# A float32 attention layer on eight cores: heads 0 and 1 projected together, value pairs in two banks, last weights loaded behind the moves

## The chip, the cores and the metric

The kernel runs on all 8 cores of one Trainium2 chip. Each core takes two of the 16 batch elements and does the same work on them, with its own copy of the weights; no core talks to another. The metric is the device time in microseconds of the slowest core, the median of several runs.

## What is computed

```python
def _L0_conv_ref(x, w_qkv, b_qkv, w_proj, b_proj):      # x: (16, 512, 32, 32)
    xr = x.reshape(B, C, S).transpose(0, 2, 1)          # C = 512, S = 1024
    qkv = (xr @ w_qkv + b_qkv).reshape(B, S, 8, 3 * d_k)   # d_k = 64
    q, k, v = jnp.split(qkv, 3, axis=-1)
    attn = jnp.einsum('bihd,bjhd->bijh', q, k) * scale
    attn = jax.nn.softmax(attn, axis=2)
    out = jnp.einsum('bijh,bjhd->bihd', attn, v).reshape(B, S, 512)
    out = out @ w_proj + b_proj
    return out.transpose(0, 2, 1).reshape(B, C, H, W) + x
```

## The kernel before

All matmuls run in a rounded float32 form, so each operand is split into a high part (rounded, made by ScalarE) and a low part (the rest, made by VectorE or GpSimd), and each product is three matmuls: high by high, high by low, low by high. `TERMS` lists these three for each of the four blocks of 128 channels, so a projection of one head's q and k for one half of the 1024 positions is 12 matmuls of 128x512 (`project_qk`), and a pair of value tiles for four heads is 24 matmuls of 128x256 (`project_v`, `first_v`).

The order of the work is written out by hand for each engine: a prologue and then a loop over two batch elements with 64 units each (`body`, 8 heads by 8 units). In unit U TensorE makes two score tiles (keys by 512 queries, L632 and L634), one tile of scores for a maximum (`first_scores`, L530, tile U + 6, two matmuls), a share of a projection (`B.group`), and the weighted values of unit U - 1 (L550, L552). ScalarE makes the exponentials twice (L827 plain, L830 rounded), GpSimd the low part of the probabilities (L1099), VectorE the sum of the probabilities (L908, L911) and the maximum (L914). The maxima are moved by SyncE's queue into a row of `q2` (`move_max`, L313), so that they enter the scores as one more product.

The prologue, where the change lies, goes like this in before. Every DMA is issued by SyncE, in program order.

- Loads: half of the weights of head pair 0 (`load_w(0, ...)`), blocks of x (`load_x_first`, eight chunks of 128x512, one half of the positions n = 0 or 1 of a block k each), the other half, the bias of q and k for all 8 heads (`bqk`, L371), the weights of head pairs 1 and 2 (768 KB each), and, when the low parts of x for n = 0 are made, those of pair 3, which go where x was staged.
- ScalarE makes the high parts of the weights of pair 0 and of x, evicts head 0 (`qk_high`, L746), makes the high parts of the weights of pairs 1, 2 and 3, then waits for the moves of head 0 and four score tiles, evicts head 1, and then the four value pairs (`v_high`, L750).
- The low part of x is made by VectorE for n = 0 and by GpSimd for n = 1 (L1077). GpSimd then makes the low parts of the value weights of pairs 0 and 1 (L1082) and of the q and k weights of pairs 1 to 3 (L1069).
- TensorE: 18 small matmuls, 24 of head 0, 12 of head 1's first half, score tiles 0 and 1 (`early_scores`, which takes its operands from `qk_h` before any move), 12 of head 1's second half, tiles 2 and 3, value pairs 0 and 1, tile 4, value pair 2, tile 5, value pair 3.
- VectorE: two copies of head 0 for the early tiles (L952, L953), its low parts (`qk_low`, L892), the maxima of tiles 0 to 3, the low parts of head 1, and then low parts of value pairs (`v_low`, L899) and the maxima of tiles 4 and 5 in turn.
- When both low parts of a head are there, SyncE issues its five moves of 256 KB within the on-chip memory (`move_head`, L306). `moved[0]` counts head 0's, `moved[1]` head 1's. The moves of head 1 are the first thing SyncE does in unit 0. Score tiles 4 to 7 need `moved[0]`, score tile 8 (in unit 2) is the first that needs `moved[1]`.

Of the eight banks of PSUM, `v_banks` gives those of the four value pairs, `qk_banks` those of the two heads, and `s1_banks` the two double banks in which the first score tiles alternate. `l_done` counts the low parts of heads, `h_done` the high parts, `vh_done` and `vl_done` those of values, `max_done` the maxima.

## Time and profile before

| | us |
|---|---|
| median of 3 runs | 513.25 (512.41 to 513.26) |
| the profiled execution | 511.82 |
| its span on the slowest core, first to last instruction | 509.9 |
| spans of the 8 cores | 508.0 to 509.9 |
| TensorE matmul busy | 495.9 (97%) |
| VectorE busy | 434.7 (85%) |
| ScalarE busy | 373.8 (73%) |
| GpSimd busy | 372.8 (73%) |

The page adds busy times up over the whole span. A timeline lists instructions in order of time, and a bracket at its end says how long the engine was idle before and what released it. The ends of matmuls are modelled, so the pace of TensorE is read from the starts. The granted TensorE clock is 1.00 in all of the first 64 us.

### The profile page before, as it was taken

How to read it: one execution, taken by the hardware profiler on the slowest of the kernel's cores; microseconds unless marked ns; L12 is line 12 of the kernel's file. 1: busy time of each engine (PE TensorE's matmuls, PEld its weight loads, DVE VectorE, ACT ScalarE, POOL GpSimd, SP SyncE). 2: the span in 40 equal slices, each digit the busy share in tenths (PEclk: the TensorE clock that was granted, in tenths of full speed). 3: DMA queues.
4: the chain of work that ended last, by engine and by line, in shares of the span. 5: the costliest groups of instructions: out<-in, count | busy, mean ns of one | idle time of the engine just before them, and what ended most of it. 6: DMA issues, size and time to landing. Idle time of an engine off the chain costs nothing.

```text
span 509.9 us, 7654 instructions; the slowest of 8 cores (508.0 to 509.9 us)
## 1 busy us (share of the span) xinstructions
PE 495.9 (97%) x2322; PEld 401.8 (79%) x2322; DVE 434.7 (85%) x579; ACT 373.8 (73%) x701; POOL 372.8 (73%) x294
## 2 busy tenths in 40 slices
PE   6999999999999998999999999999999999999996
PEld 5687767888888776888888888889888888777775
DVE  2658998989899999999889978889988998999864
ACT  4527877788787889877878667777777878888830
POOL 4827786879767899889677776777766886799850
PEclk9999999999999999999999999999999999999999
DMA  8966571505151373605156461635225261732215
GB/s 218 250 138 197 179 195 24 124 13 126 21 125 21 80 150 89 139 15 134 43 126 170 106 158 34 140 79 125 64 67 121 53 145 40 158 104 64 63 52 166
DMA packets 48503, 55.05 MB, mean 108 GB/s; under 512 B 28847, under 2 KB 30895, under 8 KB 48206
## 3 DMA queue, kind: packets, MB, share of 16 engines
q1 hardware_dynamic: 48462, 54.55, 42.8%
q8 instruction: 19, 0.31, 0.3%
q14 instruction: 22, 0.18, 0.2%
HBM read 20.91 MB, written 8.52 MB: 58 GB/s over the span
## 4 chain that ended last, share of the span: by engine, by line
PE 81%; DVE 6%; ACT 4%; issue 4%; DMA 3%; SPq 1%; POOL 1%; ACTq 0%; DVEq 0%; POOLq 0%
PE ps_g L503 18%; PE ps_o L550 10%; PE ps_o L552 10%; PE st_all L632 10%; PE st_all L634 10%; PE s L530 10%; PE ps_g L519 7%; DVE acc L911 2%; DMA rinv<-x_in 1%; DMA k<-qk_l 1%; PE st_all L536 1%; ACT p_hl L830 1%; PE st_all L537 1%; ACT p L827 1%; PE st_all L503 1%
## 5 line engine op out<-in xcount | busy, mean ns | idle before, releaser
L1099 POOL TENSOR_TENSOR p_hl<-p,p_hl 128x512 fp32r<-128x512 f32 x256 | 327.1, 1301 | 108.2 <-ACT p_hl L830 108.1
L827 ACT ACTIVATE p<-st_all 128x512 f32<-128x512 f32 x256 | 154.1, 602 | 80.7 <-PE st_all L634 67.2
L914 DVE TENSOR_REDUCE nm<-s 128x1 fp32r<-128x1024 f32 x125 | 152.3, 1218 | 28.3 <-PE s L530 26.0
L911 DVE TENSOR_TENSOR acc<-acc,p 128x512 f32<-128x512 f32 x224 | 155.0, 692 | 9.3 <-ACT p_hl L830 1.9
L830 ACT ACTIVATE p_hl<-st_all 128x512 fp32r<-128x512 f32 x256 | 154.9, 605 | 0.0
L550 PE MATMUL ps_o<-p_hl,v_hl 128*128 128x512 f32 x256 | 100.7, 393 | 0.5 <-POOL p_hl L1099 0.5
L632 PE MATMUL st_all<-q,k 128*128 128x512 f32 x256 | 100.0, 391 | 0.2 <-issue 0.2
L552 PE MATMUL ps_o<-p_hl,v_hl 128*128 128x512 f32 x256 | 100.0, 391 | 0.0
L634 PE MATMUL st_all<-q,k 128*128 128x512 f32 x256 | 99.9, 390 | 0.0
L530 PE MATMUL s<-k,q 128*128 128x512 f32 x246 | 76.9, 394 | 2.3 <-DVE nm L914 2.2
L550 PEld LDWEIGHTS ps_o<-p_hl,v_hl 128*128 128x128 f32 x256 | 48.1, 188 | 16.3 <-issue 3.6
L632 PEld LDWEIGHTS st_all<-q,k 128*128 128x128 f32 x256 | 48.1, 188 | 10.7 <-issue 0.6
L634 PEld LDWEIGHTS st_all<-q,k 128*128 128x128 f32 x256 | 48.1, 188 | 9.9
L530 PEld LDWEIGHTS s<-k,q 128*128 128x128 f32 x246 | 44.9, 188 | 14.0 <-DVE nm L914 4.5
L552 PEld LDWEIGHTS ps_o<-p_hl,v_hl 128*128 128x128 f32 x256 | 48.1, 188 | 9.5
L503 PE MATMUL ps_g<-x_h,wq_pair 128*128 128x512 f32 x136 | 46.9, 389 | 0.0
L519 PE MATMUL ps_g<-wv,x_h 128*128 128x256 f32 x144 | 29.0, 283 | 1.2 <-DVE qk_l L892 0.8
L503 PEld LDWEIGHTS ps_g<-x_h,wq_pair 128*128 128x128 f32 x136 | 25.5, 188 | 5.3
L892 DVE SCALAR_TENSOR_TENSOR qk_l<-ps_g,bqk,qk_h 128x512 fp32r<-128x512 f32 x29 | 21.6, 745 | 6.6 <-ACT qk_h L746 6.6
L503 PE MATMUL ps_g<-x_l,wq_pair 128*128 128x512 f32 x68 | 26.5, 389 | 0.0
L1063 POOL TENSOR_TENSOR o<-tmp,rinv 128x512 f32<-128x512 f32 x16 | 22.6, 1410 | 5.2 <-DVE rinv L1040 3.9
L519 PEld LDWEIGHTS ps_g<-wv,x_h 128*128 128x128 f32 x144 | 23.6, 190 | 2.7 <-DVE qk_l L892 1.2
(155 smaller groups left out, 652.0 us busy)
## 6 DMA issues: line engine op xcount, KB each, us to landing
k<-qk_h SPq DMA_DIRECT2D x32, 256.0 KB, 4.3
ring_all<-x_in SPq DMA_DIRECT2D x16, 256.0 KB, 4.2
q<-qk_h SPq DMA_DIRECT2D x16, 256.0 KB, 3.8
q<-qk_l SPq DMA_DIRECT2D x16, 256.0 KB, 4.8
k<-qk_l SPq DMA_DIRECT2D x16, 256.0 KB, 5.0
q<-q SPq DMA_DIRECT2D x31, 128.0 KB, 4.9
rinv<-rinv_d SPq DMA_DIRECT2D x31, 128.0 KB, 2.9
wq_pair<-wq_d SPq DMA_DIRECT2D x6, 512.0 KB, 4.8
```

Source lines behind the costliest of these rows:

```text
L503: mm = nc.tensor.matmul(bank, left(i, k), right(j, k), start=e == 0, stop=e == NT - 1)
L519: mm = nc.tensor.matmul(bank[:, tile * 4 * D:(tile + 1) * 4 * D], xs[j][:, k, at:at + P], weights[:, i, k, :], start=e == 0, stop=e == NT - 1)
L530: mm = nc.tensor.matmul(bank[:, cols(n)], q1[head % 2][:, it * P:(it + 1) * P], k1[head % 2][:, cols(n)], start=True, stop=True)
L550: nc.tensor.matmul(ps_o[:], values, p_h[:, slot, :], start=pair == 0 and e == 0, stop=False)
L552: mm = nc.tensor.matmul(ps_o[:], values, p_l[:, slot, :], start=False, stop=pair == 3 and e == 1)
L632: nc.tensor.matmul(st[slot % RING][:], k1[i][:, keys], q1[i][:, cols(n)], start=True, stop=False)
L634: nc.tensor.matmul(st[slot % RING][:], k2[i][:, keys], q2[:, cols(n)], start=False, stop=True).then_inc(st_done, 1)
L827: nc.scalar.activation(p[:, to, :], st[slot % RING][:], ACT.Exp, scale=SCALE)
L830: nc.scalar.activation(p_h[:, to, :], st[slot % RING][:], ACT.Exp, scale=SCALE).then_inc(st_free, 1)
L911: nc.vector.tensor_tensor(acc[:], acc[:], probs, ALU.add).then_inc(acc_done, 1)
L914: nc.vector.tensor_reduce(nm[:, it:it + 1], bank, AXX, ALU.max, negate=True).then_inc(max_done, 1)
L1099: nc.gpsimd.tensor_tensor(p_l[:, to, :], p[:, to, :], p_h[:, to, :].bitcast(f32), ALU.subtract).then_inc(pl_done, 1)
```

## The change

- TensorE projects heads 0 and 1 together: for each block of x, the three matmuls of head 0 for n = 0, of head 0 for n = 1, of head 1 for n = 0, of head 1 for n = 1.
- Value pair 0 comes between score tiles 1 and 2, pairs 1 and 2 behind tile 3, pair 3 between tiles 4 and 5. The four pairs use two banks in turn, and tiles 4 and 5 the same double bank.
- ScalarE evicts head 1 after value pair 2, and makes the high parts of the weights of pair 3 after value pair 3 instead of before.
- VectorE has the order of maxima and low parts that goes with it, and makes the low part of the last chunk of x, which GpSimd made.
- SyncE loads the weights of pair 3 after the moves of head 0 have landed and the first four rows of maxima are issued, and the bias of heads 2 to 7 in unit 1.

```diff
-        v_banks = [ps_o, acc, ps_g, ps_o]
+        v_banks = [ps_o, acc, ps_o, acc]
...
-            sp.dma_start(bqk[:], bq[0:P, :], allow_slow_non_contiguous=True).then_inc(bqk_loaded, 16)
+            sp.dma_start(bqk[:, 0:2], bq[0:P, 0:2], allow_slow_non_contiguous=True).then_inc(bqk_loaded, 16)
             for j in (1, 2):
                 load_w(j, ALL_K, w_loaded[j])
-
-            sp.wait_ge(x_low_first[0], KT)
-            load_w(3, ALL_K, w_loaded[3])
 
             sp.wait_ge(l_done, 2)
             move_head(0)
...
                 move_max(it)
+            sp.wait_ge(moved[0], 16 * MOVES)
+            sp.wait_ge(x_low_first[0], KT)
+            load_w(3, ALL_K, w_loaded[3])
...
                     if U == 1 and B.first:
+                        sp.dma_start(bqk[:, 2:HEADS], bq[0:P, 2:HEADS], allow_slow_non_contiguous=True
+                                     ).then_inc(bqk_loaded, 16)
...
+                        elif j and k == KT - 1 and n == 1:
+                            pe.wait_ge(x_low_end, 1)
...
-
-            project_qk(qk_banks[2], 0, 1, 0, range(NT)).then_inc(qk_done, 1)
+                for n in range(NH):
+                    mm = project_qk(qk_banks[2 + n], 0, 1, n, range(k * NT // KT, (k + 1) * NT // KT))
+                    if k == KT - 1:
+                        mm.then_inc(qk_done, 1)
+
             pe.wait_ge(k_copied, 1)
             pe.wait_ge(q_copied, 1)
             pe.wait_ge(h_done, NH)
             early_scores(0)
             early_scores(1)
-            project_qk(qk_banks[3], 0, 1, 1, range(NT)).then_inc(qk_done, 1)
+            for j in range(2):
+                pe.wait_ge(wv_low[j], 1)
+            pe.wait_ge(l_done, 1)
+            first_v(0)
             for it in range(2, EARLY):
                 pe.wait_ge(max_done, it - 1)
                 early_scores(it)
-
-            for j in range(2):
-                pe.wait_ge(wv_low[j], 1)
-            for pair in range(2):
-                pe.wait_ge(l_done, pair + 1)
-                first_v(pair)
+            pe.wait_ge(l_done, 2)
+            first_v(1)
+            pe.wait_ge(vl_done, 1)
+            first_v(2)
             pe.wait_ge(moved[0], 16 * MOVES)
-            for it in range(EARLY, MAX0):
-                pe.wait_ge(max_done, it - 1)
-                first_scores(0, it, s1_banks[it % 2]).then_inc(s1_done, 1)
-                if it == EARLY:
-                    pe.wait_ge(l_done, 3)
-                else:
-                    pe.wait_ge(vl_done, 1)
-                first_v(it - 2)
+            pe.wait_ge(max_done, EARLY)
+            first_scores(0, EARLY, s1).then_inc(s1_done, 1)
+            pe.wait_ge(vl_done, 2)
+            first_v(3)
+            pe.wait_ge(max_done, EARLY + 1)
+            first_scores(0, EARLY + 1, s1).then_inc(s1_done, 1)
 
             pe.wait_ge(l_done, QK0)
-            pe.wait_ge(max_done, MAX0)
             pe.wait_ge(ready, 1)
...
-            for j in (2, 3):
-                act.wait_ge(w_loaded[j], 16)
-                w_high_qk(j, ALL_K)
-                w_high_v(j)
-
-            act.wait_ge(moved[0], 16 * MOVES)
-            act.wait_ge(s1_done, EARLY)
-            for n in range(NH):
-                act.wait_ge(qk_done, n + 3)
-                qk_high(1, n, qk_banks[n + 2])
+            act.wait_ge(w_loaded[2], 16)
+            w_high_qk(2, ALL_K)
+            w_high_v(2)
+
             for i in range(V0):
+                if i == V0 - 1:
+                    act.wait_ge(moved[0], 16 * MOVES)
+                    act.wait_ge(s1_done, EARLY)
+                    for n in range(NH):
+                        act.wait_ge(qk_done, n + 3)
+                        qk_high(1, n, qk_banks[n + 2])
                 act.wait_ge(v_done, i + 1)
                 v_high(i, v_banks[i])
+            act.wait_ge(w_loaded[3], 16)
+            w_high_qk(3, ALL_K)
+            w_high_v(3)
...
-            for it in range(EARLY):
+            for it in range(2):
                 dve.wait_ge(s1_done, it + 1)
                 maximum(it, s1_banks[it % 2])
+            dve.wait_ge(vh_done, 1)
+            v_low(0, v_banks[0])
+            for it in range(2, EARLY):
+                dve.wait_ge(s1_done, it + 1)
+                maximum(it, s1_banks[it % 2])
+            for i in range(1, 3):
+                dve.wait_ge(vh_done, i + 1)
+                v_low(i, v_banks[i])
+            dve.wait_ge(s1_done, EARLY + 1)
+            maximum(EARLY, s1[:])
             for n in range(NH):
                 dve.wait_ge(h_done, n + 3)
                 qk_low(1, n, qk_banks[n + 2])
-            for i in range(V0):
-                dve.wait_ge(vh_done, i + 1)
-                v_low(i, v_banks[i])
-                if EARLY + i < MAX0:
-                    dve.wait_ge(s1_done, EARLY + i + 1)
-                    maximum(EARLY + i, s1_banks[i % 2])
+            dve.wait_ge(s1_done, EARLY + 2)
+            maximum(EARLY + 1, s1[:])
+            dve.wait_ge(vh_done, 4)
+            v_low(3, v_banks[3])
             dve.wait_ge(vl_done, V0)
```

Left out are the two places where VectorE makes the low part of the last chunk of x and GpSimd stops one chunk earlier, and ScalarE's wait for the second bias load in unit 3.

## Rows read from the trace of the kernel before

**Rows 1.** The page, part 4: shares of the chain that ended last, by engine
```profile
PE 81%; DVE 6%; ACT 4%; issue 4%; DMA 3%; SPq 1%; POOL 1%; ACTq 0%; DVEq 0%; POOLq 0%
```

**Rows 2.** The chain to 60 us, in order of time: start, us, what
```profile
22.98 7.23 DMA k<-qk_l
```

**Rows 3.** Timeline of TensorE: start, us, line, out<-in, count, idle before and releaser
```profile
13.33 0.40 PE L503 MATMUL ps_o<-x_h,wq_pair 128*128 128x512 f32 x1
...
16.76 0.40 PE L503 MATMUL acc<-x_h,wq_pair 128*128 128x512 f32 x1
...
19.54 0.39 PE L503 MATMUL ps_g<-x_h,wq_pair 128*128 128x512 f32 x1
...
23.47 0.49 PE L560 MATMUL s<-q,qk_h 64*128 64x512 f32 x1
...
24.14 0.39 PE L519 MATMUL ps_o<-wv,x_h 128*128 128x256 f32 x1
...
34.74 0.63 PE L530 MATMUL st_all<-k,q 128*128 128x512 f32 x2
...
38.07 0.40 PE L632 MATMUL st_all<-q,k 128*128 128x512 f32 x1
...
42.56 0.50 PE L550 MATMUL ps_o<-p_hl,v_hl 128*128 128x512 f32 x1 [0.36 <-POOL p_hl L1099]
...
44.05 0.62 PE L530 MATMUL s<-k,q 128*128 128x512 f32 x2
```

**Rows 4.** Timeline of ScalarE
```profile
17.20 0.69 ACT L746 ACTIVATE qk_h<-acc,bqk 128x512 fp32r<-128x512 f32 x1 [0.47 <-PE acc L503]
...
20.32 1.06 ACT L775 ACTIVATE wp_l<-o 128x1024 fp32r<-128x1024 f32 x1 [0.96 <-DMA o<-w_qkv_in]
...
38.27 0.60 ACT L750 ACTIVATE v_hl<-ps_o 128x512 fp32r<-128x512 f32 x1 [2.73 <-PE ps_o L519]
38.82 0.60 ACT L827 ACTIVATE p<-st_all 128x512 f32<-128x512 f32 x1
```

**Rows 5.** Timeline of VectorE
```profile
16.84 1.05 DVE L952 CAST q<-qk_h 64x512 fp32r<-64x512 f32 x1 [1.83 <-ACT qk_h L746]
17.92 0.42 DVE L953 CAST q<-qk_h 64x512 fp32r<-64x512 f32 x1
...
31.62 0.74 DVE L892 SCALAR_TENSOR_TENSOR qk_l<-st_all,bqk,qk_h 128x512 fp32r<-128x512 f32 x1
32.28 0.68 DVE L899 TENSOR_TENSOR v_hl<-ps_o,v_hl 128x512 fp32r<-128x512 f32 x1
32.88 1.22 DVE L914 TENSOR_REDUCE nm<-s 128x1 fp32r<-128x1024 f32 x1
```

**Rows 6.** Timeline of GpSimd
```profile
16.33 1.28 POOL L1082 TENSOR_TENSOR wv<-p,wv 128x512 fp32r<-128x512 f32 x1
18.49 1.30 POOL L1082 TENSOR_TENSOR wv<-o,wv 128x512 fp32r<-128x512 f32 x1 [0.88 <-ACT wv L779]
...
21.53 2.38 POOL L1069 TENSOR_TENSOR wp_h<-o,wp_h 128x1024 fp32r<-128x1024 f32 x1
...
39.98 7.53 POOL L1099 TENSOR_TENSOR p_hl<-p,p_hl 128x512 fp32r<-128x512 f32 x6 [11.36 <-ACT p_hl L830]
```

**Rows 7.** Timeline of SyncE's queue: issues
```profile
19.82 0.55 SPq L306 DMA_DIRECT2D k<-qk_h  x1
...
32.40 0.50 SPq L306 DMA_DIRECT2D k<-qk_h  x1
...
35.32 0.59 SPq L306 DMA_DIRECT2D k<-qk_l  x1
...
43.55 0.54 SPq L313 DMA_DIRECT2D q<-nm  x1
```

**Rows 8.** DMA issues from 32 to 36.5 us: KB each, us to landing
```profile
k<-qk_l SPq DMA_DIRECT2D x1, 256.0 KB, 5.0
```

**Rows 9.** Line L342, the loads of the weights of q, k and v: landing
```profile
DMA to landing us min/median/max: 4.9/9.6/10.3
```

More of the change, by code:

```diff
@@ L228, in attention_kernel @@
         x_low_first = [sem(f"x_low_first{n}") for n in range(NH)]
+        x_low_end = sem("x_low_end")
         k_copied = sem("k_copied")
@@ L833, in body @@
                         head, n = divmod(i, 2)
+                        if B.first and i == 4:
+                            act.wait_ge(bqk_loaded, 32)
                         act.wait_ge(qk_done, at(16, i + 1))
@@ L948, in _ @@
                                             ALU.subtract).then_inc(x_low_first[0], 1)
+            k = KT - 1
+            dve.wait_ge(x_high, 2 * k + 2)
+            nc.vector.tensor_tensor(xs[1][:, k, cols(1)], x_stage[k + KT], xs[0][:, k, cols(1)].bitcast(f32),
+                                    ALU.subtract).then_inc(x_low_end, 1)
             dve.wait_ge(bqk_loaded, 16)
@@ L1074, in _ @@
                 nc.gpsimd.memset(k2[i][0:D, :].bitcast(f32), 0.0)
-            for k in range(KT):
+            for k in range(KT - 1):
                 pool.wait_ge(x_high, 2 * k + 2)
```

## The prediction

> **What bounds the kernel now.** Three views, in this order. The page's shares of the chain of work that ended last: TensorE holds 81%, VectorE 6%, ScalarE 4%, DMA 3% [rows 1]. So the kernel is a dense TensorE stream, and only what delays TensorE at the start, at the seam between the batches or at the end can be won. Second, the chain in the first 60 us: it goes through the moves of head 0, whose last one is issued at 22.98 and lands 7.23 us later, later through ScalarE, whose first exponential comes at 38.82 [rows 2, 4]. Third, TensorE's timeline [rows 3], from the second block of x to unit 2 of the loop. The reader is to see there that the prologue is dense but for small gaps, that the loop begins at 38.07, that in unit 0 and 1 TensorE waits for others (42.56 is marked with 0.36 us for GpSimd), and that tile 8 follows without a gap. The change touches the prologue alone, so I carry it forward to one event: score tile 8, the first of head 1, at 44.05 in before [rows 3]. Behind it stands the same dense stream in both kernels, so what this tile loses or gains, I let the end lose or gain.
>
> **The projections of head 0 and 1 by block of x.** Nothing is added or removed: 48 matmuls in both. Twelve of them are issued by 13.33 in before, at a slower pace; from then on one takes 0.231 us (16.76 to 19.54 is twelve of them) [rows 3]. The slow twelve are the same number in the new order (all of block 0, whose inputs are there), so the 13th is again at 13.33. Block 1 onwards finds its inputs older than before, so the small waits for the last low parts of x go (0.3 to 0.5 us), and with them the reason for moving the last low part from GpSimd to VectorE: it costs VectorE one subtraction in a stretch where it waits anyway, and nobody is late for it. The 48th matmul starts at 13.33 + 35 x 0.231 = 21.42 and TensorE is free at 21.65.
> The price is that head 0 is ready later. Its second half ends with the 42nd matmul, started at 13.33 + 29 x 0.231 = 20.03. In before the last one started at 16.76 and ScalarE copied it at 17.20 [rows 3, 4]; so now ScalarE starts at 20.47, 3.27 us later. Behind it on ScalarE stands the value weight of pair 1, which GpSimd takes up 1.29 us after that copy and needs 1.30 us for [rows 4, 6]: 20.47 + 1.29 + 1.30 = 23.06, and the first value pair waits for it. VectorE makes head 0's two copies and two low parts. In before the first copy took 1.05 us at 16.84, the second 0.42 at 17.92 [rows 5]; during the first GpSimd ran a subtraction, 1.28 us from 16.33 on; during the second it was idle [rows 6]. I take 0.42 for both, since GpSimd now has nothing to do between the value weight of pair 0 and 21.8. First half copied by ScalarE at 19.79, its high part ready at 20.58, the copies to 21.45, the low parts (0.66 apart, 0.74 long [rows 5]) to 22.9.
> The Trainium skill (SBUF — State Buffer, "Who interferes with whom") says that a VectorE copy in its two-port mode and a GpSimd instruction exclude each other, the second blocking until the first ends; the trace's 1.05 beside 0.42 agrees. By the slow figure the moves would start 0.63 later, and the slack of the last weights, below, would be used up. That changes no term of the sum.
>
> **The moves of head 0, and the last weights behind them.** They start at 22.95. The second set of moves in before ran with nothing beside it: first issue 32.40, last issue 35.32, landing 5.0 after [rows 7, 8], so 7.9 us together. Against that, head 0's in before took 10.4 (19.82 to 22.98 + 7.23 [rows 2, 7]), as 768 KB of weights shared the queue. So the wait of the moves falls by 2.5 us, but they start 3.1 later: landed at 30.9, against 30.2. That matters little, because their users are later now: score tile 4 at 32.5.
> The last weights are issued at 30.9. SyncE waits there for the moves; behind it in its queue stands only what needs head 1, at 36.5 (below), so the wait itself costs nothing. Their landing is bounded by 4.9 and 10.3 us, the shortest and the longest of the loads of this line [rows 9]; the long ones were issued into a full queue. Alone, 768 KB should take less than the 1280 KB that need 7.9 us. I take 5.1: landed at 36.0. ScalarE wants them at 36.65. Cover 0.6 us, and past it every 0.1 us costs 0.1.
>
> **Values, scores and maxima in the new order.** A value pair is 24 matmuls and 2.9 us (34.74 to 38.07 less a score tile of two matmuls, 0.46), two early score tiles 0.67 (23.47 to 24.14) [rows 3].
> TensorE: early tiles 0 and 1 at 21.65 to 22.33; wait for the value weight, 23.1; values 0 to 26.05; early tiles 2 and 3 to 26.7; values 1 to 29.65; values 2 to 32.55; tile 4 to 33.0; values 3 to 35.9; tile 5 to 36.4. No other wait binds: the first maximum ends at 24.1, value pair 0 is evicted by 27.5 and pair 1 by 31.1, the fourth maximum ends at 29.9, the fifth at 35.2. Two banks for four pairs and one score bank for tiles 4 and 5 cost nothing there. The gap of 0.8 us at 22.3 replaces the gap of 0.8 that before has ahead of its third pair.
> VectorE: value pair 2 is free for ScalarE at 32.75 (0.20 after TensorE, as at 38.07 and 38.27), for VectorE 0.63 later; then low part 0.60, maximum 1.22, first low part of head 1 0.66, second 0.74 [rows 4, 5]: 32.75 + 0.63 + 0.60 + 1.22 + 0.66 + 0.74 = 36.6. This is when the loop may begin, against 38.07: 1.5 us won on TensorE.
> It doesn't keep it. ScalarE evicts pair 3 at 36.1, takes the high part of the last weights at 36.65, and GpSimd starts on their low part 1.21 later (20.32 and 21.53 in before) and needs 2.38 [rows 4, 6]: 36.65 + 1.21 + 2.38 = 40.25. In before GpSimd was idle by then and took its first probabilities at 39.98 [rows 6]. ScalarE's first exponential comes at 38.1 instead of 38.82, but the first weighted values wait for GpSimd: unit 1 ends 0.25 us later than in before, at 42.8 for the matmul of 42.56.
> Then score tile 8. It needs the moves of head 1. They were issued at 32.40, now when both low parts are there: 36.6. With 7.9 us, landed at 44.5. The tile would be due at 44.05 + 0.25 = 44.3, so it waits 0.2 more: 44.5, a loss of 0.45 us. That is the sum: the 1.5 us of the early start are all spent in waits of unit 0 and 1, then +0.25 for GpSimd and +0.2 for the moves.
>
> **SyncE's queue in unit 0 to 2** runs up to 4.15 us later than in before. The rest of the bias for q and k is one DMA more there (0.6 us of issue). The last row of maxima that unit 4 needs, issued at 43.55 in before, is then issued at about 46 (part of the 4.15 had been spent waiting for maxima). A unit here is 16 wide matmuls, 16 x 0.231 = 3.7 us, and tile 8 comes behind four of them, so unit 4 begins at 44.05 + 7.4 - 0.9 = 50.5 [rows 3, 7]: it has over 4 us, and I cost it at nothing. Without that cover every microsecond of it would cost one. The smaller first bias load costs nothing either: its first user is now 3 us later.
>
> **Rivals.**
> 1. *The early start is kept.* The chain after 38 us runs over ScalarE and VectorE, not over GpSimd, and ScalarE's first exponential is 0.7 us earlier. If GpSimd's split of the weights is out of the way and head 1's moves land about 1.5 us earlier than I work out, TensorE's 1.5 us reach the end: 513.25 - 1.5 = 511.75. Against it: the row of GpSimd with 2.38 us, and the regular 7.9 us.
> 2. *Head 1's moves are late* (slower). If they take the 10.4 us that head 0's took when something shared the queue, tile 8 comes at 36.6 + 10.4 = 47.0, 2.95 us after 44.05: 516.2. It decides from a landing later than 44.3. For it: they start only 0.6 us after the weights landed by my estimate, and the queue is then followed by bias and stores. Against it: nothing else of size is in flight by the sum.
> 3. *The change doesn't do what it says*: the moves of head 0 are no shorter without the weights, because they themselves fill the queue. Then they land at 22.95 + 10.4 = 33.35, the weights at 38.45, and ScalarE, whose exponentials stand behind them, is 1.8 us late; GpSimd ends at 38.45 + 3.56 = 42.0 and its first probabilities are 2.05 us later than in before: 515.3. Against it: the 7.9 us of the second set.
>
> **How the numbers follow.** The profiled execution took 511.82 us (span 509.9); with +0.45 it would take 512.3. It lies 1.43 below the median 513.25, more than the runs shown spread over (512.41 to 513.26), so I take the difference alone and add it to the median: 513.7. What can be told from no change is 0.2%, 1.03 us. My case (512.5 to 514.3) gets 0.62, rival 1 0.11, rival 2 0.14, rival 3 0.09, and 0.04 goes to my own sum being off upwards by over 0.6 us. So faster 0.11, same 0.62, slower 0.27. The range reaches from 512.0 to 515.5: it leaves out most of rival 1 and of rival 2.
>
> **What the profile after would show.** Right: 48 dense projections to 21.6; a gap near 22.3 ended by GpSimd's low value weight; head 0's moves issued near 22.95 and landed near 30.9; the last weights landed at 36; the loop begun at 36.5; GpSimd busy with the weights from 37.9 to 40.2; score tile 8 at 44.5 with a wait for the DMA of head 1. Wrong, if tile 8 stands before 43.5 or after 45.2, if ScalarE is seen waiting for the last weights, or if the pace up to 13.33 differs.

## The result: 0.37% slower, and the profile after

The changed kernel takes 1.0037 times as long as the kernel before, with a 95% interval of 1.0022 to 1.0051: 513.25 us become 515.15. In some executions two or four cores of a die run at a clock of 0.94 or less as a mean and the time is 528 us or more (3 of the 10 of the changed kernel here, none of the 10 of before); those are left out of the ratios, and where too few others remain, a median over the undisturbed dies stands in place of the ratio. The other seven runs of the changed kernel took 514.0 to 515.9 us in two groups, four up to 514.3 and three from 515.7. Their median is 514.27, that of the ten runs of before 513.09, so the plain medians are only 1.2 us apart. The profiled execution is the longest of them, 515.9 us, with a span of 513.9 us on core 1 against 509.9 on core 5 in before. So the trace shows more than the usual loss: its slowest core is 4 us longer, the ratio gives 1.9. The kernel is slower, clear of 0.2%, where the forecast had "same" as the likeliest case.

The page of the changed kernel, parts 2 and 4, the clock row and the chain by engine, the latter beside [rows 1]:

```profile
PEclk9997999999999999999999999999999999999999
...
PE 81%; DVE 5%; DMA 5%; issue 3%; ACT 3%; SPq 1%; POOL 1%; ACTq 0%; DVEq 0%; POOLq 0%
```

In the fourth slice (38.5 to 51.4 us) the granted clock is no longer full. Nothing like it is in the trace of before. The chain has 5% of DMA instead of 3%.

The chain in the first 60 us of core 1, in order of time, beside [rows 2]:

```profile
26.33 6.18 DMA k<-qk_l
32.53 6.65 DMA ring_all<-w_qkv_in
39.21 1.06 ACT os_hl L781
40.27 0.07 issue
40.34 2.36 POOL os_hl L1092
42.70 1.23 POOL p_hl L1122
```

This is the loss of this core in six rows: the moves of head 0, then the load of the last weights that waits for them, then ScalarE's high part of them, GpSimd's low part, and only then the first low part of the probabilities. In before no load or split of the last weights is on the chain at this place; there it goes from the moves of head 0 at 30.23 through head 1 and the values to ScalarE's first exponential at 38.82.

TensorE's timeline of core 1, beside [rows 3]:

```profile
13.29 0.39 PE L506 MATMUL ps_o<-x_h,wq_pair 128*128 128x512 f32 x1
...
21.26 0.39 PE L506 MATMUL st_all<-x_h,wq_pair 128*128 128x512 f32 x1
...
23.00 0.36 PE L522 MATMUL ps_o<-wv,x_h 128*128 128x256 f32 x1 [0.69 <-POOL wv L1105]
...
32.56 0.74 PE L533 MATMUL s<-k,q 128*128 128x512 f32 x2
...
36.56 0.50 PE L638 MATMUL st_all<-q,k 128*128 128x512 f32 x1
...
41.81 0.50 PE L638 MATMUL st_all<-q,k 128*128 128x512 f32 x1 [2.66 <-ACT p_hl L839]
...
44.07 0.76 PE L553 MATMUL ps_o<-p_hl,v_hl 128*128 128x512 f32 x1 [1.06 <-POOL p_hl L1122]
...
47.94 1.05 PE L533 MATMUL s<-k,q 128*128 128x512 f32 x2
```

Up to 36.56 this is the forecast, to 0.2 us. Then come a wait of 2.66 us for ScalarE and one of 1.06 for GpSimd, and score tile 8 stands at 47.94; on this core it was at 43.30 in before. From 44.07 on a matmul takes 0.43 us instead of 0.23.

ScalarE and GpSimd of core 1, beside [rows 4] and [rows 6]:

```profile
39.21 1.06 ACT L781 ACTIVATE os_hl<-ring_all 128x1024 fp32r<-128x1024 f32 x1 [2.40 <-DMA ring_all<-w_qkv_in]
40.17 0.61 ACT L785 ACTIVATE os_hl<-ring_all 128x512 fp32r<-128x512 f32 x1
40.69 0.58 ACT L836 ACTIVATE p<-st_all 128x512 f32<-128x512 f32 x1
```

```profile
40.34 2.36 POOL L1092 TENSOR_TENSOR os_hl<-ring_all,os_hl 128x1024 fp32r<-128x1024 f32 x1 [10.97 <-ACT os_hl L781]
42.66 4.96 POOL L1122 TENSOR_TENSOR p_hl<-p,p_hl 128x512 fp32r<-128x512 f32 x4
```

SyncE's queue of core 1, beside [rows 7]:

```profile
22.85 0.55 SPq L307 DMA_DIRECT2D k<-qk_h  x1
...
26.33 0.68 SPq L307 DMA_DIRECT2D k<-qk_l  x1
...
32.53 0.38 SPq L343 DMA_DIRECT2D ring_all<-w_qkv_in  x1
36.54 0.49 SPq L307 DMA_DIRECT2D k<-qk_h  x1
```

The granted clock of core 1 in stretches of 2 us (the columns are busy time of TensorE, its weight loads, VectorE, ScalarE, GpSimd, then clock, DMA share and GB/s):

```profile
42.00:44.00 2.00, 1.01 (x4) 0.48 (x3) 1.44 (x2) 2.00 (x5) 2.00 (x3) 0.93 0.99 199
44.00:46.00 2.00, 1.93 (x4) 1.20 (x5) 1.57 (x3) 0.68 (x2) 2.00 (x2) 0.50 0.39 10
46.00:48.00 2.00, 2.00 (x7) 1.52 (x6) 0.00 (x0) 0.68 (x2) 1.62 (x2) 0.50 0.43 31
48.00:50.00 2.00, 2.00 (x6) 1.59 (x5) 0.91 (x1) 1.39 (x3) 1.52 (x2) 0.50 1.03 410
```

It is at half, the lower of the two levels (1.2 GHz), from 43.7 to 50.6 us. Just before, TensorE had waited 2.66 and 1.06 us.

The eight cores differ:

| core | last weights: issued, ScalarE starts on them | clock 40 to 50 us | tile 8, after (before) | span, after (before) |
|---|---|---|---|---|
| 0 | 32.16, 36.95 | 0.83 | 44.99 (44.25) | 510.7 (509.4) |
| 1 | 32.53, 39.21 | 0.69 | 47.94 (43.30) | 513.9 (508.5) |
| 2 | 32.97, 37.67 | 1.00 | 45.39 (43.17) | 510.8 (508.9) |
| 3 | 32.96, 39.41 | 0.66 | 48.15 (43.20) | 512.6 (509.5) |
| 4 | 34.27, 38.86 | 0.83 | 46.80 (42.52) | 512.6 (508.0) |
| 5 | 32.23, 36.76 | 0.83 | 45.20 (44.05) | 510.6 (509.9) |
| 6 | 32.38, 37.79 | 1.00 | 45.30 (43.18) | 510.5 (508.7) |
| 7 | 32.25, 36.90 | 0.83 | 44.97 (43.11) | 511.6 (508.9) |

Where the clock held (cores 2 and 6) tile 8 is 2.1 to 2.2 us later and the span 1.8 to 1.9 longer. Where the weights were latest (1 and 3), the wait was longest, the clock fell for 6.8 us, and the span is 3.1 to 5.4 longer. Cores 0, 4, 5 and 7 had the weights within 0.3 us of when ScalarE wanted them and lost their clock all the same, for 3.4 us. Core 4 was late by another way: its score tile 4 stands at 34.29 against 32.56 on core 1, so everything behind it is late too.

What the clock costs can be read inside this one trace. From the start of ScalarE on the last weights to score tile 9, one unit behind tile 8, it is 11.5 and 11.1 us on cores 2 and 6, which kept the clock, and 12.4 to 13.6 on the six that lost it: 1 to 2 us more. The start of the loop is hardly earlier: over the eight cores it is at 36.2 to 38.2 us, the median 36.75, where before has 36.5 to 38.3, the median 37.2.

### The profile page after: what moved, and what is told of

Read it like the earlier page. It is cut to its first block, busy times and chain, and to the rows that moved or that the text cites. A ratio compares the mean times of both kernels' runs of the same rounds, so it can differ in the third digit from the quotient of the medians.

```text
span 513.9 us, 7656 instructions; the slowest of 8 cores (510.5 to 513.9 us)
## 1 busy us (share of the span) xinstructions
PE 498.6 (97%) x2322; PEld 404.0 (79%) x2322; DVE 434.0 (84%) x580; ACT 373.3 (73%) x701; POOL 372.1 (72%) x293
## 4 chain that ended last, share of the span: by engine, by line
PE 81%; DVE 5%; DMA 5%; issue 3%; ACT 3%; SPq 1%; POOL 1%; ACTq 0%; DVEq 0%; POOLq 0%
PE ps_g L506 19%; PE ps_o L553 10%; PE ps_o L555 10%; PE st_all L638 10%; PE st_all L640 10%; PE s L533 9%; PE ps_g L522 6%; DMA k<-qk_l 2%; DVE acc L922 2%; PE st_all L506 2%; PE st_all L539 1%; DMA ring_all<-w_qkv_in 1%; PE st_all L540 1%; SPq L307 1%; DMA ring_all<-x_in 1%
## 5 line engine op out<-in xcount | busy, mean ns | idle before, releaser
L638 PEld LDWEIGHTS st_all<-q,k 128*128 128x128 f32 x256 | 48.4, 189 | 13.6 <-ACT p_hl L839 3.1
L522 PE MATMUL ps_g<-wv,x_h 128*128 128x256 f32 x128 | 25.9, 283 | 0.4 <-DVE x_l L1023 0.4
L932 DVE TENSOR_TENSOR tmp<-ps_o,tmp 64x512 f32<-64x512 f32 x32 | 21.9, 685 | 2.7 <-ACT tmp L764 2.2
L919 DVE COPY acc<-p 128x512 f32<-128x512 f32 x32 | 21.9, 685 | 2.2 <-ACT p_hl L839 1.8
## 6 DMA issues: line engine op xcount, KB each, us to landing
wq_pair<-wq_d SPq DMA_DIRECT2D x6, 512.0 KB, 4.4
```

The costliest lines, as they stand in the source:

```text
L522: mm = nc.tensor.matmul(bank[:, tile * 4 * D:(tile + 1) * 4 * D], xs[j][:, k, at:at + P], weights[:, i, k, :], start=e == 0, stop=e == NT - 1)
L638: nc.tensor.matmul(st[slot % RING][:], k1[i][:, keys], q1[i][:, cols(n)], start=True, stop=False)
```

## The experiments

Theory A: the last weights land late, starve ScalarE, GpSimd and then TensorE, whose clock falls as a consequence. B: the clock is the larger part of the price. C: head 1's moves set the time, whatever the weights do. All edits are to the changed kernel unless it says otherwise. The ratios are to the kernel before on the same chip.

**w3_early.** The load back at its old place.

```diff
             for j in (1, 2):
                 load_w(j, ALL_K, w_loaded[j])
+            sp.wait_ge(x_low_first[0], KT)
+            load_w(3, ALL_K, w_loaded[3])
...
-            sp.wait_ge(moved[0], 16 * MOVES)
-            sp.wait_ge(x_low_first[0], KT)
-            load_w(3, ALL_K, w_loaded[3])
```

> The changed kernel, with the load of the weights of pair 3 back at its old place, ahead of the moves of head 0; its high and low parts stay where the change has them, behind value pair 3. Theory A (the late landing of these weights starves ScalarE, then GpSimd, then TensorE, and TensorE's clock falls): ScalarE no longer waits for the load, GpSimd still has the low part from about 37.9 to 40.3, head 0's moves land at about 32.5 to 33, score tile 8 comes at 44.5 to 45; the ratio to the kernel before falls from 1.0037 to about 1.001 to 1.002. Theory B (what counts is the clock, and it falls even where ScalarE didn't wait): the clock falls on most cores all the same, ratio 1.003. Theory C (head 1's moves set tile 8, whatever the weights do): tile 8 marked with a wait for a DMA at 44.5 to 45.4, ratio 1.002.

One run alone can be set beside the kernel before, 512.85 us against a median of 512.43. Over the undisturbed dies the median is 509.95 us (7 dies), in before 509.35 (46 dies). That is +0.6 us, or 0.12%. Where the load was issued on core 1 (SyncE's queue) and how long it took (DMA issues from 14 to 17 us):

```profile
15.21 0.37 SPq L343 DMA_DIRECT2D ring_all<-w_qkv_in  x1
```

```profile
ring_all<-w_qkv_in SPq DMA_DIRECT2D x1, 768.0 KB, 7.0
```

It landed at 22.2, and head 0's first move was issued at 23.86. On the eight cores it was issued at 15.2 to 15.6 and took 5.9 to 7.3 us, and the moves began at 22.1 to 24.1. So once the joint projection has made head 0 three microseconds later, the last weights at their old place are all but out of the queue when the moves begin, and there is nothing left to get out of their way. The moves took 9.1 us on core 0 (22.14 to 25.87 + 5.4), about as long as in the changed kernel. TensorE of core 1:

```profile
42.46 0.47 PE L553 MATMUL ps_o<-p_hl,v_hl 128*128 128x512 f32 x1 [0.78 <-POOL p_hl L1122]
...
43.60 0.50 PE L553 MATMUL ps_o<-p_hl,v_hl 128*128 128x512 f32 x1 [0.44 <-POOL p_hl L1122]
...
45.53 0.72 PE L533 MATMUL s<-k,q 128*128 128x512 f32 x2 [0.27 <-DMA k<-qk_l]
```

No wait for the weights, small waits for GpSimd in unit 1, and tile 8 behind the moves of head 1 (0.27 to 0.33 us on four of the eight cores): the two terms of the forecast. The clock stays at 1.00 on cores 1 to 5. Cores 6 and 7 are at 0.81 from about 19 us on. Core 0 loses the clock after GpSimd's waits of 0.78 and 0.44 us alone (0.83 as a mean from 40 to 50 us), so the fall does not need the late weights. From ScalarE's start on the weights to tile 9 it is 12.8 us on core 0 and 11.6 to 11.8 on cores 1 to 5. Theory A holds for the wait for ScalarE, and C is the next bound behind it.

**w3_right_behind.** The load issued behind the moves, without the wait for their landing.

```diff
             sp.wait_ge(l_done, 2)
             move_head(0)
+            sp.wait_ge(x_low_first[0], KT)
+            load_w(3, ALL_K, w_loaded[3])
...
-            sp.wait_ge(moved[0], 16 * MOVES)
-            sp.wait_ge(x_low_first[0], KT)
-            load_w(3, ALL_K, w_loaded[3])
```

> The changed kernel, with the load of the weights of pair 3 issued right behind the five moves of head 0, without waiting for them to land. The wait for their landing put the issue at 32.2 to 34.3 on the eight cores. Theory A: the weights land by about 35, ScalarE doesn't wait on any core, the moves of head 0 land no later than now, since the load is behind them in the queue; ratio about 1.001. Theory B: clock falls on the cores where TensorE still waits for GpSimd, ratio 1.002 to 1.003. Theory C: no change, 1.0037.

1.0012 (0.9999 to 1.0024). Without the wait the load is issued at 26.2 to 27.9 instead of 32.2 to 34.3; the moves ahead of it landed 8.3 to 8.7 us after their first issue on seven cores and 10.3 on one, in the changed kernel after 9.2 to 9.9. On that one core TensorE waited 0.50 us for them at tile 4. ScalarE waits for the weights on no core. Tile 8 of core 2 is at 44.75, with 0.30 us for head 1's moves. So the wait in SyncE's queue protected next to nothing. It would be two thirds of the loss if the 1.0037 of the other chip held here; the changed kernel itself was not run on this one. Over undisturbed dies this run is 1.0 us above the kernel before (16 dies), w3_early 0.6, the next run 0.8 (17 dies).

**filler.** Seven matmuls whose result nobody reads, in the waits of unit 1.

```diff
+            def filler(count):
+                for _ in range(count):
+                    nc.tensor.matmul(ps_g[:], ones[:], xs[0][:, 0, 0:HALF], start=True, stop=True)
...
                     for e in range(2):
+                        if U == 1 and B.first and e == 1:
+                            filler(4)
...
+                    if U == 1 and B.first:
+                        filler(3)
                     if not values_first and B.on(unit := U - 1, UNITS):
                         weighted_values(B, unit)
```

> The changed kernel, with 7 matmuls of 128x512 added in unit 1 whose result nobody reads, 4 ahead of the wait for ScalarE and 3 ahead of the weighted values that wait for GpSimd: 1.6 us of TensorE work inside waits of 0.5 to 2.7 and 1.5 us. Theory B (the fall of the granted clock is what costs most): the granted clock stays at 1.00 in 44 to 50 us and the ratio falls to about 1.001 although work is added. Theory A: the waits stay, the fill doesn't matter or costs up to 0.5 us where the waits are shorter: 1.004 to 1.005.

1.0012 (1.0000 to 1.0023), with more work on TensorE. ScalarE starts on the weights at 35.9 to 38.8, having waited for them up to 1.39 us; in the changed kernel it is 36.8 to 39.4 and up to 2.40. So the weights are late here too, but on no core as late as on cores 1 and 3 there. Core 4, the slowest here, ScalarE and then TensorE:

```profile
38.84 1.06 ACT L789 ACTIVATE os_hl<-ring_all 128x1024 fp32r<-128x1024 f32 x1 [1.39 <-DMA ring_all<-w_qkv_in]
```

```profile
39.66 1.09 PE L564 MATMUL ps_g<-x_h,ones 128*128 128x512 f32 x4
41.45 0.50 PE L644 MATMUL st_all<-q,k 128*128 128x512 f32 x1 [0.70 <-ACT p_hl L847]
...
42.50 0.86 PE L564 MATMUL ps_g<-x_h,ones 128*128 128x512 f32 x3
43.76 0.47 PE L553 MATMUL ps_o<-p_hl,v_hl 128*128 128x512 f32 x1 [0.40 <-POOL p_hl L1130]
...
46.39 0.61 PE L533 MATMUL s<-k,q 128*128 128x512 f32 x2
```

The granted clock of the same core from 44 to 50 us:

```profile
44.00:50.00 6.00, 5.56 (x24) 4.26 (x24) 4.12 (x5) 2.62 (x6) 5.84 (x5) 1.00 0.50 80
```

On all eight cores it stays at 1.00 from 40 to 50 us; in the changed kernel it does on two. Core 4 starts on the weights at the same time in both kernels (38.84 and 38.86) and has tile 8 at 46.39 and 46.80, and its span is 511.2 against 512.6. In 44 to 50 us it starts 24 matmuls where the same core of the changed kernel starts 17, and tile 9 stands at 50.02 instead of 51.66. From ScalarE's start on the weights to tile 9 it is 11.2 to 11.7 us on all eight cores, as on the two cores of the changed kernel that kept their clock. Theory B holds, in that the fall of the clock is a large part of the price. Its share is less sure: 1.0037 - 1.0012 would be 1.3 of the 1.9 us, but the two ratios are of different chips, the weights were less late here, and the intervals (1.0022 to 1.0051, 1.0000 to 1.0023) touch.

**w3_split_in_loop.** High and low parts of the last weights in units 2 to 5.

```diff
-            act.wait_ge(w_loaded[3], 16)
-            w_high_qk(3, ALL_K)
-            w_high_v(3)
...
+                    if U == 2 and B.first:
+                        act.wait_ge(w_loaded[3], 16)
+                        w_high_qk(3, ALL_K)
+                    if U == 3 and B.first:
+                        w_high_v(3)
...
-            for j in range(1, PAIRS):
+            for j in range(1, PAIRS - 1):
                 w_low_qk(j)
...
+                    if U == 3 and B.first:
+                        w_low_qk(3)
...
-    W_LATE = {2: 2, 3: 3}
-    W_STORE = {2: 1, 4: 2, 5: 3}
+    W_LATE = {2: 2, 5: 3}
+    W_STORE = {2: 1, 4: 2, 7: 3}
...
-                    if U == 6 and B.first:
+                    if U == 8 and B.first:
                         store_wv()
```

> The changed kernel, with the high and low parts of the weights of pair 3 made in units 2 to 5 of the loop instead of ahead of it (ScalarE in units 2 and 3, GpSimd in unit 3, VectorE in unit 5; the two stores that need them move to units 7 and 8). Theory A: ScalarE's first exponential comes at about 37.0, GpSimd's first low part at about 38.3, TensorE has no wait over 0.5 us in unit 1 and keeps its clock; tile 8 then waits for the moves of head 1 alone. Ratio 1.000 if head 1's moves land at 44.5 (theory C is then what is left), 0.998 if they don't bind. If instead the ratio stays at 1.003 to 1.004, the weights are not the cause.

Slower than the change itself: the undisturbed dies are at 515.4 us (7 dies), 6 us above the kernel before. TensorE of core 0:

```profile
44.81 0.73 PE L533 MATMUL s<-k,q 128*128 128x512 f32 x2 [1.46 <-DMA k<-qk_l]
...
81.23 0.57 PE L638 MATMUL st_all<-q,k 128*128 128x512 f32 x1 [3.44 <-issue]
```

Up to tile 8 it does what it should: the waits for ScalarE and GpSimd in unit 1 give way to one of 1.46 us for head 1's moves, at 44.81. That is theory C's number to 0.3 us. But near 81 us a new wait of 3.44 us appears and the granted clock is 0.84 from 76 to 84 us. Neither is in the changed kernel, whose stores stand elsewhere in SyncE's queue; here head 2's moves were issued at 63.02 and the maxima behind them until 73. That the moved stores caused the wait is likely and not shown. The edit changed another path with it, so its total says nothing about the weights.

**weights_all_as_before.** A fourth theory, D, comes in here: with the weights out of the way the moves of head 1 set score tile 8, so mending GpSimd's part alone gains nothing. The edit: load, high and low part of the last weights all where the kernel before has them.

```diff
             act.wait_ge(w_loaded[2], 16)
             w_high_qk(2, ALL_K)
             w_high_v(2)
+            act.wait_ge(w_loaded[3], 16)
+            w_high_qk(3, ALL_K)
+            w_high_v(3)
...
-            act.wait_ge(w_loaded[3], 16)
-            w_high_qk(3, ALL_K)
-            w_high_v(3)
```

with the load as in w3_early.

> The changed kernel, with load, high part and low part of the weights of pair 3 all where the kernel before has them (load ahead of head 0's moves, high part ahead of the value pairs). What is left of the change is the order of projections, values and scores. Theory D (the term I had for GpSimd is real: its low part of these weights costs 0.25 us and more in unit 1, and what remains is head 1's moves): GpSimd is idle before unit 0, the waits of TensorE for it in unit 1 go, the clock holds, and tile 8 stands at 44.4 to 45, marked with a wait for the DMA of head 1; ratio 1.000 to 1.001. Theory E (the new order itself is worth its 1.5 us once the weights are out of the way, and the moves don't bind): tile 8 at 43, ratio 0.998.

This run and the three that follow are of another chip and read from cores 4 to 7 alone. Their median in the kernel before is 509.15 us (11 runs); here it is 510.9 (7 runs). TensorE of core 5:

```profile
38.37 0.74 PE L533 MATMUL s<-k,q 128*128 128x512 f32 x2 [0.26 <-DVE nm L925]
40.50 0.73 PE L533 MATMUL s<-k,q 128*128 128x512 f32 x2 [0.46 <-DVE nm L925]
44.86 0.73 PE L533 MATMUL s<-k,q 128*128 128x512 f32 x2 [1.67 <-DMA k<-qk_l]
```

GpSimd's waits are gone, and the whole of them, and more, comes back as 1.67 us for head 1's moves: tile 8 at 44.86, as theory D has it (45.38 to 46.78 on the other three cores, whose tile 4 is 0.5 to 1.9 us later too). That the total is 1.75 us above the kernel before has a further reason, which the same core shows from 20 to 31 us:

```profile
20.00:31.00 11.00, 10.57 (x71) 9.10 (x70) 7.69 (x10) 5.85 (x9) 10.08 (x6) 0.81 0.53 121
```

A granted clock of 0.81, here from 19.6 to 34.7 us; all four of these cores have it in all four experiments of this chip, from 18 to 20 us on until 33 to 35. In the kernel before these cores have a mean clock of 1.000. A value pair takes 3.2 us there instead of 2.9. No trace of the kernel before was taken on this chip. I had not expected this fall; it comes back below.

**head1_low_first.** As the last one, and the low parts of head 1 ahead of a maximum.

```diff
-            dve.wait_ge(s1_done, EARLY + 1)
-            maximum(EARLY, s1[:])
             for n in range(NH):
                 dve.wait_ge(h_done, n + 3)
                 qk_low(1, n, qk_banks[n + 2])
+            dve.wait_ge(s1_done, EARLY + 1)
+            maximum(EARLY, s1[:])
```

> As weights_all_as_before, and VectorE makes the two low parts of head 1 ahead of the maximum of score tile 4 instead of behind it. Head 1's moves can then be issued about 1.1 to 1.2 us sooner (35.4 instead of 36.6), while tile 5 waits for the maximum, 0.6 us more on TensorE. Theory D (head 1's moves set tile 8): tile 8 comes 0.8 to 1.2 us sooner than in weights_all_as_before, ratio 0.998. Theory E: no change or 0.6 us slower.

Cores 4 to 7: 509.7 us (8 runs), 1.2 less than weights_all_as_before and 0.55 more than the kernel before. The wait for head 1's moves is gone (core 5):

```profile
37.61 0.73 PE L533 MATMUL s<-k,q 128*128 128x512 f32 x2 [0.36 <-DVE nm L925]
...
44.42 0.72 PE L533 MATMUL s<-k,q 128*128 128x512 f32 x2
```

On this core everything from the projections on is 0.7 us later than in the last experiment (tile 4 at 33.58 against 32.89), so tile 8 at 44.42 instead of 44.86 is a gain of 1.1 us. Counted from tile 4, it is 1.1 us on each of the four cores: what theory D wanted for the tile. The ratio of 0.998 that it wanted did not come.

**weights_in_unit_1.** Load right behind the moves, high parts in units 1 and 2, low part on GpSimd in unit 1, the stores left alone.

```diff
-            for j in range(1, PAIRS):
+            for j in range(1, PAIRS - 1):
                 w_low_qk(j)
...
+                    if U == 1 and B.first:
+                        act.wait_ge(w_loaded[3], 16)
+                        w_high_qk(3, ALL_K)
+                    if U == 2 and B.first:
+                        w_high_v(3)
...
+                    if U == 1 and B.first:
+                        w_low_qk(3)
```

> The changed kernel with the load of pair 3 issued right behind the moves of head 0, ScalarE making its high parts in units 1 and 2 and GpSimd its low part in unit 1; stores and VectorE's part stay where they are. It repeats w3_split_in_loop without what went wrong there (the stores moved to units 7 and 8 held SyncE's queue up and TensorE waited 3.4 us near 76 us). Theory D: no wait for GpSimd in unit 1 beyond 0.4 us, tile 8 bound by head 1's moves at about 44.5, ratio 1.000 to 1.001. If GpSimd's 2.4 us in unit 1 only move the wait to the weighted values of unit 2 or 3, a new wait of 1 to 2 us on TensorE shows there and the ratio is 1.002.

Cores 4 to 7: 510.5 us (8 runs). Tile 8 of core 5 at 45.12, with 1.72 us for head 1's moves: the same picture as weights_all_as_before, by another way, and no new wait for GpSimd behind it.

**load_later_still.** The load held back until head 1 is there.

```diff
             sp.wait_ge(moved[0], 16 * MOVES)
+            sp.wait_ge(l_done, QK0)
             sp.wait_ge(x_low_first[0], KT)
             load_w(3, ALL_K, w_loaded[3])
```

> The changed kernel with the load of pair 3 held back further, until the low parts of head 1 are there (issue at about 36.7 instead of 32.2 to 34.3, in front of head 1's moves). It doubles the suspected cause. Theory A with B (each microsecond that the load lands late costs one, and the clock falls on top): it lands at about 42 to 43, ScalarE waits 5 to 6 us, TensorE waits about as long, the clock falls on all cores, head 1's moves land 2 us later as they share the queue; ratio 1.012 to 1.016. Theory C (head 1's moves alone set the time): 2 us later only, ratio 1.006 to 1.008.

Cores 4 to 7: 517.5 us (11 runs), 8.35 more than the kernel before, a factor of 1.016. Core 5, ScalarE and TensorE:

```profile
46.18 1.06 ACT L782 ACTIVATE os_hl<-ring_all 128x1024 fp32r<-128x1024 f32 x1 [8.18 <-DMA ring_all<-w_qkv_in]
```

```profile
48.78 0.79 PE L639 MATMUL st_all<-q,k 128*128 128x512 f32 x1 [8.43 <-ACT p_hl L840]
```

The load shares the queue with head 1's moves and takes 8.3 us on this core, 5.9 to 9.0 over the eight; ScalarE and TensorE wait as long, and the clock is at 0.50 from 43.4 to past 56 us. Head 1's moves are slower too, 11.6 to 14.9 us, but no core has tile 8 marked with a wait for them. The upper end of theory A with B; C is out as the only cause.

**The last four ran on yet another chip**, on which the kernel before took 516.81 us as a median, with cores 0 to 3 at a mean clock of 0.987.

**change_again.** The changed kernel as it is.

> The changed kernel itself, as the measure for the runs beside it on the same chip. Ratio 1.003 to 1.004 as before; on the cores with the latest weights the granted clock falls to 0.50 between 41 and 50 us.

1.0038 (1.0009 to 1.0066): the loss repeats. Its traces look otherwise, though. Only cores 0, 5 and 7 have the clock fall after 40 us (0.83 from 40 to 50); the weights were taken up at 36.4 to 38.6. But all eight have a granted clock below 1.00 earlier, 0.84 to 0.95 as a mean over 18 to 36 us. Core 1, in the stretch of 20 to 22 us, is at 0.81, and stays there until nearly 34. How the loss divides between the two kinds of fall here is not shown.

**low_first_again.** head1_low_first on this chip.

> The same kernel as head1_low_first (weights of pair 3 all as in the kernel before, low parts of head 1 ahead of the maximum of tile 4), on another chip. On the first one all kernels with the joint projection had a granted clock of 0.81 from 20 to 34 us, which the kernel before had not, so its ratio there says too little. If that stretch is the chip's, the ratio here is 0.998 to 0.999 and the version beats the kernel before. If tile 8 is still at 44.4 or later with the clock at 1.00, the order of the change has nothing to win and the ratio is 1.000 to 1.001.

1.0020 (0.9994 to 1.0046). The ratio is above both values of the forecast, and neither of its conditions was met: the 0.81 is there again (core 4 from 18 to 24 us, core 1 from 20 to 34). On core 4 tile 8 stands at 42.76, earlier than on seven of the eight cores of the trace of before; on core 1 at 45.62. But core 4 has the earliest tile 4 as well (31.84), so that the order wins where the clock stays up is not shown. No version here beats the kernel before.

**right_behind_and_filler.** Both edits at once.

> The changed kernel with the load of pair 3 right behind the moves of head 0 and the seven filler matmuls in unit 1. Each alone gave 1.0012. Theory A (one cause: late weights, with the clock as its consequence): together they give no more than one alone, 1.001, since right behind there is no fall of the clock left to mend. Theory F (two causes that add): 1.000.

1.0027 (0.9998 to 1.0056). The interval is wide: it holds 1.0012, what either alone gave on the other chip, it just holds 1.000, and it overlaps that of the changed kernel beside it. So it decides neither between A and F nor whether the two edits help at all on this chip. Its trace has no fall to 0.50 on any core; the 0.81 from about 18 us on is there on six.

**joint_projection_alone.** The kernel before, with the projections of both heads by block of x.

```diff
                     if k == KT - 1:
                         mm.then_inc(qk_done, 1)
-
-            project_qk(qk_banks[2], 0, 1, 0, range(NT)).then_inc(qk_done, 1)
+                for n in range(NH):
+                    mm = project_qk(qk_banks[2 + n], 0, 1, n, range(k * NT // KT, (k + 1) * NT // KT))
+                    if k == KT - 1:
+                        mm.then_inc(qk_done, 1)
...
-            project_qk(qk_banks[3], 0, 1, 1, range(NT)).then_inc(qk_done, 1)
```

> The kernel before, with only the order of the projections changed: heads 0 and 1 together by block of x. Everything else (value pairs, maxima, weights, loads) as before. It shows what the first part of the change costs by itself: head 0's moves start at about 22.9 with the weights of pair 3 ahead of them in the queue and land at 31.5 to 33; TensorE waits for them and for head 1's first low part, the loop starts at about 40 and tile 8 stands at 46; ratio 1.003 to 1.004. If the moves, having the queue more to themselves by then, land at 30.5, the loop starts at 38.5 and the ratio is 1.001.

1.0036 (1.0005 to 1.0068). TensorE of core 6, one of the later ones:

```profile
24.95 0.55 PE L560 MATMUL s<-q,qk_h 64*128 64x512 f32 x1 [1.29 <-DVE nm L916]
...
26.08 0.50 PE L560 MATMUL st_all<-q,qk_h 64*128 64x512 f32 x1 [0.58 <-DVE nm L916]
...
33.32 0.73 PE L530 MATMUL s<-k,q 128*128 128x512 f32 x2 [0.81 <-DMA k<-qk_l]
...
34.83 0.47 PE L519 MATMUL ps_g<-wv,x_h 128*128 128x256 f32 x1 [0.78 <-DVE qk_l L894]
...
48.61 0.62 PE L530 MATMUL s<-k,q 128*128 128x512 f32 x2
```

Without the rest of the change the joint projection pays for the late head 0 with waits for the maxima of its first tiles (1.29 and 0.58 us), for its moves and for head 1's low part; tile 8 stands at 45.6 to 48.9. The clock falls to 0.81 near 20 us on all eight cores, and on six of them a second time, to about 0.6 as a mean over 4 us, between 26 and 38 us. So on this chip the first part of the change by itself loses as much as the whole. In the whole change value pair 0 stands where the waits for the maxima are, and those waits are gone from its traces.

## Why the prediction was right or wrong

The range held the result (515.15 within 512.0 to 515.5), near its upper end, and by its width rather than by the sum; the likeliest case missed: 513.7 was forecast, 0.62 stood on "same", 0.27 on "slower". What came was nearer to rival 3, with 515.3, which had 0.09.

| step | forecast | core 1 |
|---|---|---|
| 48th projection matmul starts | 21.42 | 21.26 |
| ScalarE copies head 0's second half | 20.47 | 20.32 |
| first value pair, after GpSimd | 23.1 | 23.00 |
| first move of head 0 | 22.95 | 22.85 |
| its moves landed, last weights issued | 30.9 | 32.53 |
| last weights landed | 36.0 | 39.18 |
| score tile 4 | 32.55 | 32.56 |
| loop begins | 36.6 | 36.56 |
| GpSimd on the last weights | 37.9 to 40.25 | 40.34 to 42.70 |
| score tile 8 | 44.5 | 47.94 |

- **The order of projections, values and maxima** was right to 0.2 us on core 1 in every row up to the start of the loop; other cores are up to 1.7 us later from the projections on (tile 4 at 32.26 to 34.29). The choice of 0.42 us for both copies of head 0 was right: they took 0.42 each, and GpSimd was idle from 16.99 to 21.61. That agrees with the Trainium skill (SBUF — State Buffer, "Who interferes with whom"), by which a VectorE copy in its two-port mode and a GpSimd instruction lock each other out.
- **The first step that failed is a size: the moves of head 0.** I took 7.9 us from head 1's moves in before. Head 1's take 7.9 to 8.1 us in before on all cores, and in the changed kernel on seven of eight. Head 0's took 9.2 to 9.9 in the changed kernel, with no load beside them, only four rows of maxima of 0.5 KB each issued right behind, and 9.1 with the load at its old place (w3_early, core 0). The 10.4 us that were to fall by 2.5 were the slowest core's as well: with the weights beside them head 0's moves took 8.8 to 10.8 us over the eight cores of before, mostly 9.4 to 9.8, so there was next to nothing to win. Rival 3 had this: the moves are hardly shorter without the weights.
- **The second is the load:** 5.1 us forecast, 4.5 to 6.7 measured. The two errors together put the weights up to 3.2 us late, against a cover of 0.6.
- **The third is the price.** "Past it every 0.1 us costs 0.1" left out that TensorE is idle for that time and that its granted clock falls to 0.50 afterwards. Inside the trace of the changed kernel the fall costs 1 to 2 us up to tile 9, and the filler run, which holds the clock, has 1.0012. GpSimd's own term, which I had at 0.25 us, brought waits of 1.08 and 0.44 us, and in w3_early 0.78 and 0.44 behind which core 0 lost its clock.
- **The base was a late core.** I took 44.05 for tile 8 from the slowest core of before [rows 3]; on the other cores but one it is at 42.5 to 43.3, the median 43.2. Against that the same forecast of 44.5 would have been a loss of 1.3 us, slower beyond the 0.2%. The medians over cores went from 43.2 to 45.35 for tile 8. The early start shrinks in the same way: 38.07 to 36.5 was forecast, the medians over cores are 37.2 and 36.75, so 0.5 us were won and not 1.5.
- **The two waits of the sum are there:** GpSimd's split of the last weights in unit 1, and head 1's moves at tile 8, are what is left when the late load is undone (w3_early, +0.6 us; w3_right_behind, 1.0012), and taking the first away leaves the second (1.67 us, weights_all_as_before). In the changed kernel itself the late load stands in front of both.
- **Rival 1** (the early start is kept) has nothing for it: no run kept the early start of the loop. **Rival 2** is out: head 1's moves took 7.9 to 8.9 us.

What stays open: why head 0's moves take 1.3 to 2 us longer than head 1's with no load beside them. On seven of the eight cores one of the five issues took 1.5 to 1.9 us instead of 0.6 to 1.0, which is part of it; the rows of maxima right behind may be another, as in w3_right_behind, where they come behind the load, seven cores need 8.3 to 8.7. And how much of the loss on the last chip belongs to the early fall of the clock to 0.81, as no run here removes it.

## What to carry to other kernels

A wait put into a DMA queue "to keep the queue clear" has to be priced by what stands behind it on the compute engines, with the slowest core's landing and not the median's; issuing the load right behind, with no wait, left the moves no longer on seven of eight cores here. When a step ahead of it is made later by the same change, look again whether the collision that one meant to avoid still takes place. And a wait in a dense TensorE stream can cost more than itself, since the clock fell behind waits like these on six of eight cores; if the wait can't go, matmuls without a use can hold the clock, as they did in the filler run. And a forecast is better made from the median of the cores than from the slowest one of a trace, whose own delays it takes for the kernel's.

## What I had not expected of the hardware

- In the changed kernel the granted clock was 0.50 for 3.4 us behind waits of TensorE of 0.5 to 0.6, 1.1 and 0.44 us (cores 0, 4, 5 and 7), and for 6.8 us with a wait of 2.4 to 2.7 us (cores 1 and 3), though the engine was at work again; with waits of 0.4 to 1.0, 1.05 and 0.44 us it stayed at 1.00 on cores 2 and 6. Matmuls then start 0.43 us apart instead of 0.23.
- On the last two chips nearly every core of every trace with the joint projection has a granted clock of 0.81 from 16 to 20 us on, for 4 to 16 us, in the middle of dense TensorE work. Cores 4 to 7 of these chips had a mean clock of 0.996 to 1.000 with the kernel before. In the trace of the changed kernel on the chip of the first comparison there is none; its 0.37% came with another fall.
